# First attention of a four-layer kernel: reciprocals spread by fp32 matmuls, and maxima written negated in fp16 into two buffers in turn

**Profiler page.** The page is one execution under the profiler, slowest core; times in us unless marked ns, Lnnn a source line. Parts: engine busy times, 40 slices in busy tenths (PEclk is TensorE's granted clock), DMA queues, the critical chain, the costliest instruction groups (busy, mean ns, idle before and its releaser), DMA issues.

```text
span 876.3 us, 13253 instructions
## 1 busy us (share of the span) xinstructions
PE 725.2 (83%) x4706; PEld 363.7 (42%) x4720; DVE 674.8 (77%) x1330; ACT 498.7 (57%) x726; POOL 381.2 (44%) x378
## 2 busy tenths in 40 slices
PE   6986886888878995878999989994875788878887
PEld 2333642433335772433444444441322344444444
DVE  3988378799845773687998933498897888989996
ACT  5796353777774552643666663558453364554464
POOL 0000205466653661510100000027997998999960
PEclk9997796899998995895999998987699899999999
DMA  9500000000025117300000000304538344545451
GB/s 358 237 1 0 4 0 1 1 20 31 21 77 157 44 39 235 90 1 1 3 2 2 3 1 1 120 15 149 171 134 215 121 161 161 179 163 190 140 169 48
DMA packets 41185, 75.97 MB, mean 87 GB/s; under 512 B 8431, under 2 KB 26296, under 8 KB 40096
## 3 DMA queue, kind: packets, MB, share of 16 engines
q1 hardware_dynamic: 36800, 67.41, 23.3%
q0 software_dynamic: 4320, 7.72, 2.7%
HBM read 59.28 MB, written 17.01 MB: 87 GB/s over the span
## 4 chain that ended last, share of the span: by engine, by line
PE 35%; DVE 28%; issue 14%; ACT 14%; POOL 4%; DMA 3%; SPq 1%; DVEq 0%; POOLq 0%; ACTq 0%
DVE arena L2028 5%; DVE band L2035 4%; DVE ttr_out L939 4%; DVE xq L939 3%; PE ps L749 3%; DVE arena L925 3%; POOL arena L2107 2%; PE ps L614 2%; PE ps L1367 2%; ACT ps L1914 2%; PE ps L295 2%; PE ps L727 2%; PE ps L708 1%; ACT arena L816 1%; DVE arena L908 1%
## 5 line engine op out<-in xcount | busy, mean ns | idle before, releaser
L2028 DVE TENSOR_TENSOR_SCAN arena<-ps,arena 128x1024 f32<-128x1024 f32 x64 | 146.6, 2291 | 22.0 <-ACT ps L1914 9.4
L816 ACT ACTIVATE arena<-ps 128x1024 f32<-128x1024 f32 x128 | 124.4, 1025 | 43.6 <-PE ps L738 27.0
L1914 ACT ACTIVATE ps<-arena,negA 128x1024 f32<-128x1024 f32 x64 | 71.5, 1117 | 101.3 <-DVE arena L2028 100.5
L1771 PE MATMUL ps<-band,w 128*128 128x512 f32 x256 | 122.7, 602 | 0.0
L925 DVE TENSOR_REDUCE arena<-ps 128x4 f32<-128x1024 f32 x64 | 76.1, 1218 | 12.2 <-PE ps L716 11.1
L2107 POOL TENSOR_TENSOR arena<-arena,gate 128x1024 f32<-128x1024 f32 x32 | 75.6, 2362 | 8.7 <-issue 5.7
L2035 DVE TENSOR_TENSOR band<-arena,ps 128x1024 f32<-128x1024 f32 x64 | 76.6, 1197 | 1.8 <-PE ps L1662 1.7
L993 POOL COPY arena<-arena 128x128 f32<-128x128 f32 x32 | 8.5, 295 | 158.1 <-PE ps L749 140.4
L2107 POOL TENSOR_TENSOR arena<-arena 128x1024 f32<-128x1024 f32 x32 | 75.1, 2363 | 4.1 <-DMA arena<-b_dram 2.4
L1662 PE MATMUL ps<-xq,sel 128*128 128x512 bf16 x115 | 36.6, 391 | 47.3 <-DVE band L2035 45.2
L749 PE MATMUL ps<-arena 128*32 128x256 f32 x1024 | 73.7, 409 | 1.3 <-ACT arena L816 1.2
(11 more groups left out here) (385 smaller groups left out, 1661.4 us busy)
## 6 DMA issues: line engine op xcount, KB each, us to landing
gate<-b_dram SPq DMA_DIRECT2D x32, 512.0 KB, 3.9
arena<-b_dram SPq DMA_DIRECT2D x32, 512.0 KB, 4.4
wf<-pack1f_dram SPq DMA_DIRECT2D x1, 3076.0 KB, 14.5
wf<-bias_rows SPq DMA_DIRECT2D x1, 3072.0 KB, 15.7
exp_in<-band SPq DMA_DIRECT2D x2, 1032.0 KB, 18.6
exp_out<-band SPq DMA_DIRECT2D x2, 1024.0 KB, 20.5
e_in<-band SPq DMA_DIRECT2D x2, 1024.0 KB, 25.6
arena<-e_out SPq DMA_DIRECT2D x4, 512.0 KB, 5.8
```

Of the source, the lines that this page charges most:

```text
L816: act.activation(probs[g % 2][:, 2 * pr:2 * pr + 2, :, :].rearrange("p h k n -> p (h k n)"), PAIRS[l][("S2", i, b)], ACT.Exp).then_inc(A[" ...
L1771: mm = pe.matmul(ps[:, j, :], ident, hc[i % 2][:, j * CH:(j + 1) * CH], start=False, stop=True, skip_group_check=True)
L1914: act.activation(dA_ps, dt3[:, cb, hf * HALF:(hf + 1) * HALF], ACT.Exp, scale=negA[:, cb * STATE + n:cb * STATE + n + 1]).then_inc(M["dA"], 1)
L2028: dve.tensor_tensor_scan(hst[i % 2], dA_ps, dbu[i % 4], 0.0, ALU.mult, ALU.add).then_inc(M["scan"], 1)
```

**Timings so far.**

| | us |
|---|---|
| three runs of the kernel | 873.12, 878.82, 872.53 (median 873.12) |
| the profiled execution | 878.14 |
| its span on the core | 876.3 |
| part of the span from MT of batch 2 to MT of batch 7 | 177.6 to 247.4 |

**Computes.**

```
q = split_heads(_binlinear(x, Wq, bq))
k = split_heads(_binlinear(x, Wk, bk))
v = split_heads(_binlinear(x, Wv, bv))
att = jnp.einsum('bhtd,bhsd->bhts', q, k) * scale
att = jax.nn.softmax(att, axis=-1)
y = jnp.einsum('bhts,bhsd->bhtd', att, v)
y = y.transpose(0, 2, 1, 3).reshape(B, T, C)
return _binlinear(y, Wp, bp)
```

**Change tried.** In the first attention only: DD is the reciprocal alone; R multiplies the reciprocals as they are, in fp32, with an fp32 copy of the table (spread32, in memory that the second attention uses for something else), 4 matmuls in place of 8; the reduction of S1 writes the negated maximum straight into the fp16 channel that MT reads, for which there are two buffers, used by even and odd batches; NM is gone, and MT waits for the last reduction instead. Before the batches DVE clears the second buffer and makes spread32.

```diff
+        spread32 = ttr_out[:, :, :].rearrange("p h n -> p (h n)").bitcast(F32)
+        neg_maxes = [neg_max, xq[:, 0:2 * G4 * P].bitcast(F16).rearrange("p (b g c) -> p b g c", b=2, g=G4)]
...
-        ORDERS = {1: '''S1.0 MT ... S2.7 NM Y''',
+        ORDERS = {1: '''S1.0 MT ... S2.7 Y''',
...
                     elif kind == "MT":
...
-                        pe.wait_ge(*A.at("nm_done", b + 1))
+                        if l == 1:
+                            pe.wait_ge(*A.at("s1_done", (b + 1) * UNITS))
+                        else:
+                            pe.wait_ge(*A.at("nm_done", b + 1))
+                        negated = neg_maxes[par] if l == 1 else neg_max
...
-                                mm = pe.matmul(out_[:, g * SEQ + qb * P:g * SEQ + (qb + 1) * P], neg_max[:, qb, g, :], ident16[:, :],
+                                mm = pe.matmul(out_[:, g * SEQ + qb * P:g * SEQ + (qb + 1) * P], negated[:, qb, g, :], ident16[:, :],
...
                     elif kind == "R":
                         pe.wait_ge(*A.at("d_done", b))
                         for n in range(4):
+                            if l == 1:
+                                mm = pe.matmul(ONE[:, n * P:(n + 1) * P], spread32[:, n * P:(n + 1) * P], rec_t, start=True, stop=True)
+                                continue
                             pe.matmul(ONE[:, n * P:(n + 1) * P], spread16[:, n * P:(n + 1) * P], rec_hi, start=True, stop=False)
                             mm = pe.matmul(ONE[:, n * P:(n + 1) * P], spread16[:, n * P:(n + 1) * P], rec_lo, start=False, stop=True)
...
             step(dve.memset(neg_max, 0.0))
+            if l == 1:
+                step(dve.memset(neg_maxes[1], 0.0))
...
+                step(dve.tensor_copy(spread32, spread16[:, :]))
             low(2)
...
                         dve.wait_ge(*A.at("d_ps", b))
+                        if l == 1:
+                            dve.reciprocal(rec_t, ONE[:, 0:P]).then_inc(A["d_done"], 1)
+                            continue
                         dve.reciprocal(rec_t, ONE[:, 0:P]).then_inc(A["rec_step"], 1)
...
                         if l == 1:
-                            dve.tensor_reduce(row_max[1 - par][:, :, g, 2 * pr:2 * pr + 2].rearrange("p b h -> p h b"),
-                                              PAIRS[l][("S1", i, b)].rearrange("p (h b n) -> p h b n", h=2, b=2), AX_X, ALU.max)\
+                            firsts = neg_maxes[1 - par].rearrange("p b g (h r) -> p b g h r", r=STRIP)[:, :, g, 2 * pr:2 * pr + 2, 0]
+                            dve.tensor_reduce(firsts.rearrange("p b h -> p h b"),
+                                              PAIRS[l][("S1", i, b)].rearrange("p (h b n) -> p h b n", h=2, b=2), AX_X, ALU.max, negate=True)\
                                 .then_inc(A["s1_done"], 1)
```

**Outcome.** Run time went down by 0.89%.

| | before | after |
|---|---|---|
| median of 8 runs each, us | 876.5 (872.53 to 878.82) | 868.59 (865.62 to 871.1) |
| profiled execution, us | 878.14 | 869.92 |
| its span, us | 876.3 | 868.1 |
| start of MT of batch 0 to start of MT of batch 7, us | 100.06 | 94.30 |

The ratio of the times is 0.9911, with a 95% interval of 0.9885 to 0.9937: 5.5 to 10.1 us less.

What follows compares the result with a forecast made beforehand. No single engine was taken to bound the whole span; plain batches, with DVE nearest to full, would become PE-bound. Batches gain 4.6 us and the clock 1.0, together 5.6, taking 873.12 to 867.5; range 863 to 875.

Steps and rivals of the forecast that it cites:

- DVE's wait: PE's idle 1.05 us before S2.4, behind DVE's cast and subtraction held by POOL; its going gives 1.03 a plain batch.
- R's size: The fp32 R at the batch's end: eight records at 0.11, taken as 0.45 us longer, bounds 0 and 1.6.
- with PE as the bound: Plain batches fall from 13.70 to 12.74 us, PE then running without a wait as it did before.
- ACT's: PE's wait for ACT before S1.7, which can start earlier because S2.4 comes early; 0.38 us gained a plain batch.
- Batch 2: R's extra time falls into PE's 0.82 wait for DVE behind R; gain taken as 0.1 us, at most 0.96.
- The clock: Batch 5's fall to the low clock, right behind the wait before S2.4, goes with that wait; 1.0 us gained.
- Batch 1 and batches 7 and 8: Batch 1, where S1.7 waits for a transposition, gains 0.7 us; batches 7 and 8, without reductions, 0.
- NM, negation, prologue: Dropping NM, negating in the reduction, and the clearing and fp32 table before the batches: each taken as 0 us.
- Weight loads that don't hide: Rival: each of R's eight records stands behind its own load, R grows by 1.6; 877.4 us, chance 0.07.
- take the wait over: Rival: ACT runs later than forecast, S1.7 gives back S2.4's gain, plain batch gains 0.3; 871 us, chance 0.17.
- A pass for the negation: Rival: negating costs 0.24 us more per reduction, also before batch 0; 876 us, chance 0.05.
- Both falls gone: Rival: the clock falls of batches 2 and 5 both go, batch 2 becomes like the others; 865.9 us, chance 0.16.

Runs made afterwards that it cites:

- the last kernel: Changed kernel with output projection Y issued one batch later, between D and S2.2, RR and ACT's weight cast also moved; 864.38 us, ratio 0.985 against the kernel before.
- second profile of before: The kernel before, unchanged, profiled again; 879.39 us, 99.83 from MT of batch 0 to MT of batch 7.
- the four profiles with the wait: Kernel before twice, new maxima alone, changed kernel with cast and subtraction put back from SBUF; 99.8 to 100.2 us from MT of batch 0 to MT of batch 7.
- the four without it: Changed kernel twice, fp32 spread alone, changed kernel with cast and subtraction from PSUM; 93.1 to 94.3 us from MT of batch 0 to MT of batch 7.
- second profile of the changed kernel: The changed kernel, unchanged, profiled again; 869.7 us, ratio 0.99 against the kernel before.
- sixteen in a row: Changed kernel with each of R's four fp32 matmuls given twice, so sixteen records; 878.97 us, plain batches 13.47.

**Why the prediction was right, and where it was not.**

**The number: right, in part by luck.** The 5.6 us forecast lie at the lower edge of the 5.5 to 10.1 measured. That 867.5 is only 1.1 from the measured 868.59 comes of two errors that nearly cancel: it started from 873.12, 3.4 below the median of eight runs, and its gain was 2.3 smaller than that between the medians. The stage without falls of the clock gives 5.8 (worked out below); what the medians show beyond that is not tied to the change by any run.

**DVE's wait: right, to its times.** The prediction walked from the end of the reciprocal to R and S1.7. Counted from MT of batch 4, it put R at 8.52, S2.6 at 9.53 and S1.7 at 9.70; measured were 8.44, 9.53 and 9.62. The cause it gave, POOL's hold on SBUF operands, was tested with the two instructions reading SBUF and reading PSUM, and is shown.

**R's size: a little small, and its place different.** The step took 0.45 for R and 0.11 a record from the earlier trace rows; R takes 0.53 more than before and 0.136 a record. It said "with PE as the bound". The runs show that only half. With a shorter R the batch does not shrink, because S1.7 waits for ACT and the step before it for DVE; R has just grown to the end of that wait. In the prediction's own terms the gain of 1.04, where 0.96 was forecast, is 1.11 from DVE's wait and 0.46 from ACT's, less 0.53 for R: each of the three is larger by 0.08 than it was taken. On the chain that ended last PE stands alone only from S2.3 on, and the two waits ahead of it, named by the prediction as ones that stay, were worth 0.8 a batch in the last kernel, with the other moves that it makes.

**Batch 2: mis-sized, 0.93 to 1.04 instead of 0.1.** The term rested on one profile, in which the low clock made PE late at exactly this place and so hid the wait before S2.4. At full clock batch 2 takes 14.30 before and 13.37 after. The stall of the plain batches was there all along, and the wait behind R went from 0.95 (full clock) to 0.67 as R grew into it.

**The clock: open.** "This wait goes, so I take 1.0 for it" tied the fall in batch 5 to the wait before S2.4. The second profile of before has 13.70 in batch 5 with that wait in it, so the wait does not bring a fall each time; its fall stands in batch 3, at the same place behind the wait. The first profile of the changed kernel falls in batch 6, at another place:

```profile
232.58 0.39 PE L736 MATMUL ps<-arena 32*128 32x256 f16 x4 [0.52 <-ACT arena L825]
232.90 1.56 PE L758 MATMUL ps<-arena 128*32 128x256 f32 x16
```

The PV that takes 1.07 in the other batches takes 1.56 here, behind waits that every batch has. Across the runs a fall costs a batch 1.0 to 1.3 (0.1 where it stood in batch 2) and comes none to two times in batches 2 to 6. Without falls batches 1 to 6 gain 0.7, 0.9 and four times 1.04 (batch 6 went from 13.26 to 12.23), some 5.8, where the prediction had 4.6: batch 2 makes most of the difference. With falls the four profiles with the wait and the four without it are 6.6 apart in the mean, so 0.8 goes with the clock. These profiles thus speak for the term of 1.0 but do not show it, and the sum of 5.6 comes near the 5.8 without falls only because a term for the clock stands where batch 2 was missing.

**Batch 1 and batches 7 and 8: right.** Batch 1 gained 0.71 (0.7 was taken). From MT of batch 7 to the end of the last Y it took 18.5 before; 18.5 in the second profile of the changed kernel, and 19.05 in the first, whose last Y ran at the low clock (2.07 instead of 1.55).

**NM, negation, prologue: right at nothing.** The kernel with the maxima alone has the time of before, the reduction its length. The copy of the table falls into DVE's idle time before the batches, as the earlier trace rows had it:

```profile
112.94 0.43 DVE L893 CAST ttr_out<-spread 128x512 f32<-128x512 f16 x1
114.44 0.75 DVE L874 SCALAR_TENSOR_TENSOR arena<-ps,bq_s,arena 128x512 f16<-128x512 f32 x1 [1.06 <-ACT arena L775]
```

DVE still waits 1.06 for ACT behind it.

**The rivals.** Weight loads that don't hide would need 0.19 us a record or more to turn the gain into a loss; measured were 0.136, and 0.124 with sixteen in a row. The price of a load in this rival was misread: the 0.30 in the earlier trace rows runs from the start of one load to the end of the next, which overlaps it, and each lasts 0.19, not 0.15; and 0.26 a record would make R 1.5 longer, not 1.6. The forecast does not use either figure. The sentence of the Trainium skill that spoke for this rival (TensorE: Matmul & The Clock Gate, Part 3, on packing small matmuls) does not fit this trace: R's records all use the same rows, and they come closer together than one load lasts. ACT did not take the wait over before S1.5; it holds S1.7 by less than 0.1, and the plain batch gained 1.04, not 0.3. A pass for the negation is excluded by the reductions' 1.23. Both falls gone is what the second profile of the changed kernel shows in batches 2 to 6 and the first does not, so this case is not the kernel's alone; its other half, batch 2 like the others, came at full clock with 0.93.

**What to carry to other kernels.**

When a short DVE instruction takes several times its usual length, look at what POOL has in SBUF at that moment before counting operations; taking the source from PSUM, or dropping the step, can be worth far more than its own duration. Where a fix is bought with longer work on another engine, check whether that work ends in the shadow of a third: R grew by 0.53 for free, and the next 0.9 cost 0.82. And before a term is built on the clock in one batch, profile the kernel twice: what moves between two profiles of the same kernel can't be read off one of them.

**What the hardware showed beyond that.**

The fp32 matmuls of 128 columns came closer together than either of their rows in the trace is long: 0.124 to 0.136 apart, with 0.275 for a record and 0.19 for a load. DVE's cast of 128 columns cost 0.29 from PSUM with POOL busy or quiet, and 0.23 to 0.99 from SBUF. And a fall of the clock can hide a stall: in batch 2 of the first profile of before it took the place of 1.12 us of waiting at a cost of 0.11 to the batch.
